# Second LayerNorm's moments moved from VectorE to ScalarE, with splits, a root chain and stores placed elsewhere in the step

### Which function is being tuned?

```python
x = x + xattn(layernorm(x), ctx_768, Wq, Wk, Wv, Wo, bo)      # 8 heads of 64, 64 context rows per sequence
x = x + ffn(layernorm(x), gate_w, bias, W1, W3, W2, sw1, sw3, sw2)

def layernorm(x, eps=1e-05):
    m = mean(x); v = var(x)
    return (x - m) / sqrt(v + eps)

def ffn(X, ...):
    scores = sigmoid(X @ gate_w.T)                 # 32 experts
    idx = top_k(scores + bias, 4); w = scores at idx, divided by their sum
    # each expert takes at most 512 tokens, in token order
    ye = (silu(xe @ W1) * (xe @ W3)) @ W2          # per expert, hidden width 256
    return sum of the four weighted ye rows + (silu(X @ sw1.T) * (X @ sw3.T)) @ sw2.T   # shared expert
```

### Which lines change?

- VectorE's residual add behind the attention (L1053 of before) also writes the row's sum through its accumulator; `bn_stats` and `bn_aggr` are gone from VectorE.
- ScalarE, at the end of its step, scales that sum into a shift and makes one pass of squares over the row, with an accumulator, for the variance (`moments2`); the mean for the normalisation is taken from the shift.
- The split of the transposed input (`XT_SPLIT`) becomes the first work of the step on ScalarE and on GpSimd.
- The root chain's first operation moves behind the routing marks, the others move earlier in VectorE's step, the last ahead of the shared expert's gate.
- On SyncE the result store, the token load and the store of the routing weights move behind the step's DMA transposes.
- In `v_bound` the one-off maximum of Wo comes first.

```diff
 shift1 = sb("shift1", [P, 2], F32)
-waste = sb("waste", [P, 2, D], BF16)
+waste = sb("waste", [P, 3, D], BF16)
 mv = sb("mv", [P, 2, 2, 2, 2], F32)
...
 rs = sb("rs", [P, 2, 2, 2], F32)
-st2 = sb("st2", [P, 4, 6], F32)
+sum2 = sb("sum2", [P, 2], F32)
+shift2 = sb("shift2", [P, 2, 2], F32)
 nb2 = sb("nb2", [P, 2, 2], F32)
...
 p_lo, x1_done, x2_lo = sem("p_lo"), sem("x1_done"), sem("x2_lo")
-sum1_done, shift1_done, var1, bn2, agg2 = sem("sum1_done"), sem("shift1_done"), sem("var1"), sem("bn2"), sem("agg2")
+sum1_done, shift1_done, var1, shift2_done, var2 = sem("sum1_done"), sem("shift1_done"), sem("var1"), sem("shift2_done"), sem("var2")
 wasted = sem("wasted")
...
                     load_context(bp)
-            for k in range(2):
-                g = group_at(n, OUT + k)
-                if g is not None:
-                    sp.wait_ge(g_free, g * 4 + 3 + k)
-                    sp.wait_ge(u_free, g * 4 + 3 + k)
-                    sp.dma_start(out_pairs[2 * g + k], x_pair(g, k)).then_inc(out_stored[g % XRING][k], 16)
-            q = pair_at(n, X_LOAD)
-            if q is not None and q >= 4:
-                load_tokens(q // 2, q % 2)
-            g = group_at(n, W_STORE)
-            if g is not None:
-                sp.wait_ge(w_ready, g + 1)
-                sp.dma_start(w_groups[g][:, :, D:ROW], wfull[:, g % 2]).then_inc(w_stored[g % 2], 16)
             t = at(n, X2)
...
                     sp.dma_start_transpose(turned[:, t % 2, :, :], part[:, :]).then_inc(p_turned, 16)
+            for k in range(2):
+                g = group_at(n, OUT + k)
+                if g is not None:
+                    sp.wait_ge(g_free, g * 4 + 3 + k)
+                    sp.wait_ge(u_free, g * 4 + 3 + k)
+                    sp.dma_start(out_pairs[2 * g + k], x_pair(g, k)).then_inc(out_stored[g % XRING][k], 16)
+            q = pair_at(n, X_LOAD)
+            if q is not None and q >= 4:
+                load_tokens(q // 2, q % 2)
+            g = group_at(n, W_STORE)
+            if g is not None:
+                sp.wait_ge(w_ready, g + 1)
+                sp.dma_start(w_groups[g][:, :, D:ROW], wfull[:, g % 2]).then_inc(w_stored[g % 2], 16)
             for e in range(4):
...

+        def moments2(n):
+            t = at(n, X1)
+            if t is not None:
+                q = t // 2
+                m, r = q + LATER, slice(t % 2, t % 2 + 1)
+                act.wait_ge(x1_done, t + 1)
+                after(act, scaled, q - 1)
+                act.activation(shift2[:, q % 2, r], sum2[:, r], ACT.Copy, scale=-(D ** -1.5)).then_inc(shift2_done, 1)
+                act.wait_ge(shift2_done, t + 1)
+                act.wait_ge(root, (m - 2) * NEWTON + 1)
+                after(act, var2, t)
+                act.activation(waste[:, 2, :], x_tile(t), ACT.Square, bias=shift2[:, q % 2, r], scale=D ** -0.5,
+                               accum_out=mv[:, m % 2, 1, t % 2, 1:2]).then_inc(var2, 1)
+
         def step(n):
...
                 act.activation(down_sb[:, :, :], down_raw, ACT.Copy).then_inc(down_ready, 1)
+            t = at(n, XT_SPLIT)
+            if t is not None:
+                act.wait_ge(xt_loaded[t % 2], t // 2 * 16 + 16)
+                after(act, scores_done, t - 1)
+                act.activation(xt_h[:, t % 2, :, :], xt[:, t % 2, :, :], ACT.Copy).then_inc(xt_hi, 1)
+
             b, j = chunk_at(n, 2)
...
                 act.activation(x2_h[:, :], x2[:, t % 2, :], ACT.Copy).then_inc(x2_hi, 1)
-
-            t = at(n, XT_SPLIT)
-            if t is not None:
-                act.wait_ge(xt_loaded[t % 2], t // 2 * 16 + 16)
-                after(act, scores_done, t - 1)
-                act.activation(xt_h[:, t % 2, :, :], xt[:, t % 2, :, :], ACT.Copy).then_inc(xt_hi, 1)

...
                 moments(n)
+                moments2(n)
             for c in range(2):
...
                     moments(n)
+                    moments2(n)
                     act.wait_ge(u_free, g * 4 + c + 1)
...
         def step(n):
+            t = at(n, XT_SPLIT)
+            if t is not None:
+                pool.wait_ge(xt_hi, t + 1)
+                after(pool, scores_done, t - 1)
+                pool.tensor_tensor(xt_l[:, t % 2, :, :], xt[:, t % 2, :, :], xt_h[:, t % 2, :, :].bitcast(F32),
+                                   ALU.subtract).then_inc(xt_lo, 1)
             for c in range(2):
...
             file(at(n, TABLE), 0, 2)
-            t = at(n, XT_SPLIT)
-            if t is not None:
-                pool.wait_ge(xt_hi, t + 1)
-                after(pool, scores_done, t - 1)
-                pool.tensor_tensor(xt_l[:, t % 2, :, :], xt[:, t % 2, :, :], xt_h[:, t % 2, :, :].bitcast(F32),
-                                   ALU.subtract).then_inc(xt_lo, 1)
             file(at(n, TABLE), 2, TOP)
...
                 if later >= 0:
-                    dve.wait_ge(agg2, 2 * later + 2)
+                    dve.wait_ge(var2, 2 * later + 2)
                     after(dve, x2_done, 2 * later - 2)
...
                 dve.wait_ge(root, (m + 1) * NEWTON)
-                dve.scalar_tensor_tensor(nb2[:, later % 2, :], mv[:, r, 1, :, 0], -1.0, rs[:, r, 1, :], ALU.mult,
+                dve.scalar_tensor_tensor(nb2[:, later % 2, :], shift2[:, later % 2, :], D ** 0.5, rs[:, r, 1, :], ALU.mult,
                                          ALU.mult).then_inc(scaled, 1)
...
         def v_bound(bp):
-            dve.wait_ge(kv_read, bp * 2 + 2)
-            after(dve, bound_set, bp)
-            dve.tensor_reduce(v_max[:, :], vbd[:, :, :, :].rearrange("p b q j -> p (b q j)"), AX.X, ALU.max,
-                              apply_absolute_value=True).then_inc(v_max_done, 1)
             if bp == 0:
...
                                   apply_absolute_value=True).then_inc(maxima, 1)
+            dve.wait_ge(kv_read, bp * 2 + 2)
+            after(dve, bound_set, bp)
+            dve.tensor_reduce(v_max[:, :], vbd[:, :, :, :].rearrange("p b q j -> p (b q j)"), AX.X, ALU.max,
+                              apply_absolute_value=True).then_inc(v_max_done, 1)
             dve.wait_ge(v_max_done, bp + 1)
...

-        def aggregate2(t):
-            m = t // 2 + LATER
-            dve.wait_ge(bn2, t + 1)
-            dve.wait_ge(root, (m - 2) * NEWTON + 1)
-            after(dve, scaled, t // 2 - 1)
-            dve.sem_inc(passed, 1)
-            dve.bn_aggr(mv[:, m % 2, 1, t % 2, :], st2[:, t % 4, :]).then_inc(agg2, 1)
-
         def gate(g, c):
...

-            roots(n, 0)
             if members is not None:
...
                 slot_place(slots)
+            roots(n, 0)
             b, j = chunk_at(n, 2)
...
                 dve.tensor_tensor(x2_l[:, :], x2[:, s13 % 2, :], x2_h[:, :], ALU.subtract).then_inc(x2_lo, 1)
+            roots(n, 1)
             if weights is not None:
...
                 dve.tensor_reduce(top_s[:, :], heads, AX.X, ALU.max).then_inc(max_done, 1)
+            roots(n, 2)
             if weights is not None:
                 weigh_ops(weights, 1)
-            roots(n, 1)
             if s8 is not None:
...
                                   ALU.subtract).then_inc(below_done, 1)
+            roots(n, 3)
             if weights is not None:
                 weigh_ops(weights, 2)
-            roots(n, 2)
             if s9 is not None:
...
                                          p_h[:, :], ALU.mult, ALU.subtract).then_inc(p_lo, 1)
-            roots(n, 3)
+            roots(n, 4)
             if weights is not None:
                 weigh_ops(weights, 3)
-            roots(n, 4)
             if s8 is not None:
...
                 dve.tensor_reduce(sums[:, :], prob[:, s8 % 2, :, :], AX.X, ALU.add).then_inc(sum_done, 1)
+            roots(n, 5)
             if s10 is not None:
...
                 dve.wait_ge(scale_step, c * 5 + 5)
+                after(dve, shift2_done, s10 - 1)
                 dve.scalar_tensor_tensor(x_tile(s10), O_ps[:, :], o_scale[:, c % 2:c % 2 + 1], x_tile(s10),
-                                         ALU.mult, ALU.add).then_inc(x1_done, 1)
-            roots(n, 5)
+                                         ALU.mult, ALU.add, accum_out=sum2[:, s10 % 2:s10 % 2 + 1]).then_inc(x1_done, 1)
+            roots(n, 6)
             bp = bound_job(n)
...
                 dve.reciprocal(rsum[:, :], sums[:, :]).then_inc(rsum_done, 1)
-            if s10 is not None:
-                dve.wait_ge(x1_done, s10 + 1)
-                after(dve, agg2, s10 - 3)
-                dve.bn_stats(st2[:, s10 % 4, :], x_tile(s10)).then_inc(bn2, 1)
-            roots(n, 6)
+            roots(n, NEWTON)
             for c in range(2):
...
                     gate(up[c], c)
-            roots(n, NEWTON)
             for j in range(2):
...
                 route_sigmoid(early)
-            if s10 is not None:
-                aggregate2(s10)
             if early is not None:
```

### Where does the old version spend its time?

The page is one execution under the profiler, slowest core; times in us unless marked ns, Lnnn a source line. Parts: engine busy times, 40 slices in busy tenths (PEclk is TensorE's granted clock), DMA queues, the critical chain, the costliest instruction groups (busy, mean ns, idle before and its releaser), DMA issues. The chain is left out here.

```text
span 1883.7 us, 31528 instructions
## 1 busy us (share of the span) xinstructions
PE 1686.2 (90%) x8928; PEld 1041.3 (55%) x8928; DVE 1506.9 (80%) x3578; ACT 960.2 (51%) x1992; POOL 1254.6 (67%) x1109
## 2 busy tenths in 40 slices
PE   6996899889999999999999999999745999999991
PEld 4663456556655655665665566555323665555550
DVE  4886789889999998999999999999833777676671
ACT  4664456556555655655565565655302444444440
POOL 2344566666767766666776676777676777888864
PEclk8998899999999999999999999999876999999996
DMA  8669997976657677666676765676535999999975
GB/s 216 155 140 104 130 149 155 152 162 154 164 145 154 165 158 166 160 153 148 153 176 154 161 165 148 153 178 151 128 108 160 215 227 220 220 233 226 226 142 78
DMA packets 474465, 308.60 MB, mean 164 GB/s; under 512 B 339122, under 2 KB 381362, under 8 KB 474292
## 3 DMA queue, kind: packets, MB, share of 16 engines
q1 hardware_dynamic: 429236, 237.07, 55.4%
q0 software_dynamic: 45056, 69.52, 19.3%
HBM read 134.07 MB, written 105.25 MB: 127 GB/s over the span
## 5 line engine op out<-in xcount | busy, mean ns | idle before, releaser
L732 POOL DMA_INDIRECT slot_table<-tok,slot x512 | 529.7, 1035 | 129.3 <-issue 125.9
L426 PE MATMUL O_ps<-m_h,pt_h 128*128 128x512 f16 x512 | 205.0, 400 | 71.2 <-DMA pt_l<-p_l 70.6
L1233 POOL DMA_INDIRECT out<-ye,idx x128 | 203.1, 1587 | 74.7 <-issue 34.7
L411 PE MATMUL S_ps<-a_h,xt_h 128*128 128x512 f32 x512 | 221.0, 432 | 5.9 <-issue 3.7
L750 POOL TENSOR_TENSOR xt_l<-xt,xt_h 128x512 fp32r<-128x512 f32 x128 | 166.3, 1299 | 83.0 <-ACT xt_h L644 81.4
L756 POOL TENSOR_TENSOR prob<-prob,rsum 128x512 f32<-128x512 f32 x128 | 134.8, 1053 | 124.0 <-DVE rsum L1067 122.8
L1377 DVE TENSOR_TENSOR xe_l<-TE_ps,xe_h 128x512 f16<-128x512 f32 x128 | 88.1, 691 | 146.3 <-ACT xe_h L1335 146.3
L667 ACT ACTIVATE prob<-S_ps,rs 128x512 f32<-128x512 f32 x128 | 88.0, 687 | 227.4 <-DVE S_ps L1032 225.1
L426 PE MATMUL O_ps<-m_l,pt_h 128*128 128x512 f16 x512 | 203.3, 397 | 0.0
L426 PE MATMUL O_ps<-m_h,pt_l 128*128 128x512 f16 x512 | 203.1, 397 | 0.0
L411 PE MATMUL S_ps<-a_h,xt_l 128*128 128x512 f32 x512 | 201.3, 393 | 0.0
(11 more groups left out here) (188 smaller groups left out, 4600.4 us busy)
## 6 DMA issues: line engine op xcount, KB each, us to landing
xt<-in_xT SPq DMA_DIRECT2D x128, 256.0 KB
xr<-in_x SPq DMA_DIRECT2D x64, 512.0 KB, 3.8
x2aug<-x SPq DMA_DIRECT2D x128, 256.0 KB
out<-xr SPq DMA_DIRECT2D x64, 512.0 KB, 3.7
up_w<-in_w SPq DMA_DIRECT2D x64, 256.0 KB, 5.0
slot_table<-tok,slot POOLq DMA_INDIRECT x512
down_raw<-in_w SPq DMA_DIRECT2D x32, 256.0 KB, 6.6
pt_h<-p_h SPq DMA_TRANSPOSE x128
```

The source lines that it names most:

```text
L411: last = pe.matmul(S_ps[t % 2][:, :], left[:, kc, :], right[:, b % 2, kc, :], start=(m == 0), stop=(m == 3 * KD - 1))
L426: last = pe.matmul(O_ps[:, :], left[:, t % 2, p, :], right[:, b % 2, p, :], start=(m == 0), stop=(m == 3 * PAIRS - 1))
L732: pool.indirect_dma_start(table, bass.IndirectOffsetOnAxis(ap=slot[:, g % 2, i, q:q + 1], axis=0), tok[:, t:t + 1], None, bounds_check=SLO ...
L1233: pool.indirect_dma_start(out, bass.IndirectOffsetOnAxis(ap=idx[:, e, c:c + 1], axis=0), ye[:, e % 4, c, :], None, bounds_check=TOKENS + P ...
```

### How long did it take before?

| | before |
|---|---|
| time, median of 3 | 1884.89 us (1879.2 to 1888.07) |
| the profiled execution: time, span | 1885.53 us, 1883.7 us |
| TensorE busy (PE) | 1686.2 us, 90% |
| VectorE (DVE) | 1506.9 us, 80% |
| GpSimd (POOL) | 1254.6 us, 67% |
| ScalarE (ACT) | 960.2 us, 51% |
| mean granted TensorE clock | 0.951 of full speed |

### What did the forecast say?

TensorE was taken to bound the token phase; 18 us and 12 us of its transpose waits plus 4 us of clock made 34 us, discounted to 29, giving 1856 us, with 8 chances in 10 for 1828 to 1884 us.

### Did it help?

The edit saved 2.6% of the run time.

The changed kernel takes 1834.92 us (median of 9 runs, 1832.35 to 1839.79) beside 1884.43 us (10 runs, 1877.86 to 1888.42) for the kernel before: the ratio is 0.9743, 95% interval 0.9726 to 0.976, a gain of 49.5 us. The profiled execution after has a span of 1839.8 us (before: 1883.7), so 43.9 us can be followed in the two traces; the traced execution after took 1841.99 us, 7.1 us more than the median.

The account below looks back on a forecast made before the run.

Parts of the forecast that it names:

- TensorE sets the pace: Token phase: TensorE, busy 291.64 of 300 us from 400 to 700 us, is the pacer; other engines count only ending its waits.
- Two thirds (18 us): From 400 to 1270 us: 18 of the 26.6 us TensorE waits for the low part's transpose come back.
- A third (12 us): From 130 to 400 us, DMA share 0.91: 12 of the 36.4 us waiting for the low part's transpose come back.
- The clock: From 130 to 400 us: clock at 0.94 instead of 0.99 loses about 14 us of 270; 4 us come back.
- VectorE's 85 us: Batch-norm pass, 665 ns a tile over 128 tiles: off the path, giving slack, low part up to 0.7 us earlier.
- more comes from SyncE: SyncE's queue: no more 56.8 us waiting for the residual, nor 512 KB loads and stores ahead of the transposes.
- 34 us discounted to 29: Whole trace: the 34 us gain is cut to 29 for waits that reappear elsewhere.
- The strongest way to the other side: ScalarE's step end: waiting for the residual add and token loads delays splits 0.15 us a tile, about 1904 us; slower 0.12.
- 16 ahead of it: From 130 to 400 us: 12 us of transpose waits and 4 us of clock expected back.

### Why was the prediction right in the direction and too small in the size?

The main cause: TensorE's matmuls that mix the values with the probabilities stood waiting for the DMA transpose of the probabilities' low part, because SyncE issued that transpose late. In the kernel before, between steps 48 and 128 (a step handles one tile of 128 tokens), eleven such waits lasted over 1 us, and in every one the transpose was issued 1.37 to 4.87 us after VectorE had finished the low part: SyncE's one queue first had the result store, whose residual it waited for, the token load and the other transposes. Moving the stores and the moments, and nothing else, took the kernel from 1901.12 to 1856.93 us (ratio 0.9773, 0.9729 to 0.9817), and the whole change took 1862.81 us on the same chip; TensorE's wait between 400 and 1270 us fell from 26.6 us to 4.3 and 2.4 us. Either edit alone gave 0.9817 (stores, 10.0 us of the wait left) and 0.9908 (moments, 12.9 us left). How the moved moments help is open in part: with stores and moments moved, VectorE finished the low part no earlier (7.85 us after TensorE began the step in which it is made, in the median of these steps, as before), so an earlier low part is not the shown way; with the moments alone moved, the mean time from the low part to its issue fell from 1.14 to 0.78 us.

The prediction was 1856 us (1828 to 1884), a gain of 29 us. The measured time is 1834.92 us, 49.5 us less than before; on a second chip the gain was 38.3 us. The two traces differ by 43.9 us. The steps:

- *TensorE sets the pace, and time on another engine counts only where it ends a wait of TensorE.* Right. After the change TensorE is busy 299.95 of 300 us between 700 and 1000 us, and no wait of TensorE between 400 and 1270 us shows a cost of the 1.1 us a tile more on ScalarE. With splits and root chain back in their old places VectorE was busy 1433.5 us instead of 1377.4, and the kernel was no slower.
- *Two thirds (18 us) of the 26.6 us of waits after 400 us come back.* Right, and a little low: 22.4 us came back.
- *A third (12 us) of the 36.4 us of waits between 130 and 400 us come back, and 4 us of clock with them.* This step failed. The wait in that window fell by 3.6 us to 32.8, the granted clock stayed at 0.94, and by steps there was no gain at all: from step 8 to 40 the wait rose from 28.7 to 34.8 us and the stretch took 337.7 us instead of 325.6. The prediction took those waits for late issues as well. They are late landings in the main: in six of the eight waits before, 7.1 to 11.4 us passed from the issue of the transpose to the mix, beside 2.7 to 5.6 us in the stalls between steps 48 and 128; the DMA share is 0.91 in that window and 0.67 to 0.69 behind it. The transpose issued at 192.62 us, 0.2 us after the low part, released TensorE only at 201.96, 9.3 us later. After the change it took 8.2 to 13.8 us between 150 and 260 us, so an earlier place in the queue did not shorten that. In the two longest waits (9.2 and 8.4 us) the issue was late too, by 3.2 and 3.4 us. Whether the change itself lengthens this stretch stays open: two executions of the changed kernel on two chips differ there by 11 us, and the kernel before was traced on one chip only.
- *The clock.* The prediction counted the clock between 130 and 400 us and put it at nothing after 400 us. There six of the eleven stalls were followed by mixes at the lower clock: their 12 matmuls took 4.12 to 4.29 us (870.52 to 874.81 us in one), beside 2.60 us undisturbed (646.38 to 648.98), 9.8 us in all, and none after the change. Behind the other five, one of them 2.69 us long, the clock stayed full. The Trainium skill, "TensorE: Matmul & The Clock Gate", Part 1, says that the array runs at 1.2 GHz unless activity releases it, and gives start-to-start times of 426.7 and 215.7 ns for 512 columns at the two levels; the trace agrees, with 430 ns behind the stall and 210 to 230 ns ahead of it.
- *VectorE's 85 us are slack only, the low part comes up to 0.7 us earlier, and more comes from SyncE.* Half right. In time the stores alone gave more (0.9817 beside 0.9908, on one chip). But in steps 48 to 128 the moments alone gained as much (21.7 beside 20.4 us), with a low part only 0.3 us earlier in the median (7.58 us after the step's begin beside 7.85). It is 1.1 us earlier after the whole change (6.79 us), together with the moved splits and root chain, which bring no time.
- *34 us discounted to 29 for waits that reappear elsewhere.* Waits did grow, but in steps 8 to 40, as above; between 400 and 1270 us no new one appeared. The middle gained far more than the discount took off.
- *The strongest way to the other side: ScalarE, in order, waits for VectorE's residual add and delays the next splits.* It did not happen: ScalarE's whole wait for the residual add between 400 and 1270 us was 1.9 us, in two waits.

Why the gain was larger than forecast: the 34 us before the discount were 18 after 400 us and 16 ahead of it. In the traces steps 48 to 128 gained 38.8 us (24.7 of idle time, 9.8 of clock, 4.3 not followed), the stretch up to step 48 lost 3.1 us (2.6 and 6.4 gained, 12.1 lost), and the part from step 128 on, which the sum left out, gained 8.2 us for a reason that was not followed. That the time fell inside the range is in part luck, as a term that failed and terms that were left out stood against each other. The 5.6 us between 43.9 and 49.5 are mostly that the traced execution after was slower than the median (1841.99 beside 1834.92 us).

### What carries over to other kernels?

Where one queue issues both bulk stores and the transposes that the pacing engine waits for, a store that waits for its data holds back every transpose behind it; put it last in the step (here this alone gave a ratio of 0.9817). A short wait of TensorE can cost more than its length, when the matmuls behind it run at the lower clock: here one of 2.69 us brought 1.7 us more, and six of eleven brought 9.8 us; the length alone did not tell which, as another of 2.69 us brought nothing. And a busy engine that does not set the pace can still be worth relieving (the moments alone: ratio 0.9908), though its own finishing times need not show why. A wait whose length is the landing in a saturated DMA stretch was not cured by an earlier issue: with the stores moved, the transposes there still took 8.2 to 13.8 us to reach TensorE.

### What did the hardware show that was not expected?

Some operations of VectorE last much longer while GpSimd runs a tensor operation. In the kernel before (timeline, GpSimd's split and VectorE's low part):

```profile
649.68 1.29 POOL L750 TENSOR_TENSOR xt_l<-xt,xt_h 128x512 fp32r<-128x512 f32 x1
649.69 1.84 DVE L1040 SCALAR_TENSOR_TENSOR p_l<-prob,p_h 128x512 f16<-128x512 f32 x1
```

Between 450 and 1270 us, 20 of the 81 low parts overlapped such an operation, and these took 1.81 us on average, the others 0.68. After the change none of 85 overlaps one or is hit. That goes with the new places of the splits and the root chain: with only stores and moments moved 28 of 85 low parts took over 0.9 us, and with only the stores or only the moments put back none did. Small operations were hit before (one of 128x4 took 1.57 us at 861.98, beside 0.16 in the median) and some still are, here four elements a row for 2.37 us, with two GpSimd operations running back to back from 842.34 to 844.66:

```profile
842.33 2.37 DVE L836 TENSOR_SCALAR nt<-mv 128x4 f32<-128x4 f32 x1
...
842.34 1.07 POOL L773 TENSOR_TENSOR prob<-prob,rsum 128x512 f32<-128x512 f32 x1
843.34 1.32 POOL L758 TENSOR_TENSOR xt_l<-xt,xt_h 128x512 fp32r<-128x512 f32 x1
```

The Trainium skill, "SBUF — State Buffer", section "SBUF: two separate sides", says that VectorE (with two SBUF inputs or in a two-port mode) and GpSimd share a pair of ports as an exclusive lock, held for the whole instruction. The trace agrees: 1.84 us is close to GpSimd's 1.29 us and then the usual 0.68 us. This is also part of why VectorE's busy time fell by 130.2 us (1506.9 to 1376.7), more than the batch norm's 665 + 158 - 82 = 741 ns a tile, 95 us, that left it: with stores and moments alone it was 1433.5 us, with the whole change on the same chip 1377.4 us. These 56 us brought no time, as that kernel took 1856.93 us beside 1862.81.
